# Gram rows in three blocks of two parts, with half of the equal rows copied on VectorE, the values evacuated by ScalarE and x kept by GpSimd

## Chip, cores and metric

The kernel runs on one core of a Trainium2 chip. The metric is the device time of one execution in microseconds, the lower the better. Where the profile is read, times are microseconds from the start of its span. Engines: PE is TensorE, DVE is VectorE, ACT is ScalarE, POOL is GpSimd, SP is SyncE, which here issues nearly all DMAs.

## What is computed

Four conditioned layers, each added to x. x is 16 batches of 256 tokens of 256 features; a style of 128 numbers per batch gives each batch its own weights. In numpy's manner, cut to what matters:

```python
# layer 0: attention between the 16 heads of one token, 16 features a head
kx = modulated_linear(x, s, k_aff, k_w, k_b).reshape(B, N, 16, 16)
scores = einsum('bnhd,bnjd->bnhj', kx, kx) / sqrt(16)
o = einsum('bnhj,bnjd->bnhd', softmax(scores), kx).reshape(B, N, 256)
x = x + modulated_linear(o, s, o_aff, o_w, o_b)
# layer 1: modulated linear, demodulated, clipped
x = x + clip(modulated(x) * d + b1, -256, 256)
# layer 2: low rank, gated, with a residual of its own
x = x + (relu(x @ w_down[b]) @ w_up[b] + x)
# layer 3: a 256x256 weight per batch, product of U[b] (256x30) and V (30x256)
x = x + x @ (U[b] @ V) + u_last[b] @ V
```

## The kernel before

The batches are taken two at a time in eight steps (i = 0 to 7, 512 tokens each, features on partitions). Each engine has an instruction list written out by hand in program order: a part that sets up weights and tables, then `body(s, stages)` for each step. In a step the attention of pair s (stage B) runs beside layers 0 to 3 of the pair before it (stage C), beside the preparation of the pair after it (K, P: its keys and their parts) and of the one behind that (X: its x transposed). All waits are on semaphores. There is no scheduler: the order of the lists and the waits decide everything.

The scores need f32 accuracy from bf16 products. So VectorE and GpSimd split the keys into three bf16 parts, h, m and l (`split_high` L739, `residue` L490 on GpSimd, `split_middle` L744, `split_low` L749). SP copies the parts into `gram`, a left and a right operand, where each of the 16 features of a head stands on its own partition rows: row g + 6d of a side holds part g of feature d, six parts a side by the strings

```python
LEFT_PARTS = "hhhmml"
RIGHT_PARTS = "lmhhmh"
```

so that one product over 96 rows sums h·l, h·m, h·h, m·h, m·m and l·h. That makes twelve DMAs of 264 KB a step, `gram<-part_h`, `gram<-part_m`, `gram<-part_l` (L373). Two more rows, 96 and 97, hold a mask that keeps the two batches apart; SP writes them once for each of the two buffers (`mask_rows`, L346).

The rest of an attention step, in four quarters n: `scores` (PE, L1019), `shift` by the row maximum (DVE, L758 and L761), `exponent` (ACT, L600), `row_sums` (DVE, L768 and L771), `normalise` (POOL, L483), `transpose` of 32x32 blocks (DVE, L778), `spread_diagonal` into a block diagonal (ACT, L611), `values` (PE, L1035), `o_evacuate` from PSUM to `o_rows` (DVE, L790). When all four quarters are there, SP copies `o_rows` into `o_t` by four DMAs (L406), since the tokens must get back onto the free axis; `project_o` (PE, L1065) of the next body waits for the last of them. Behind it come `add_l0` (DVE, L798), `layer1` (PE, L1075), `evacuate_l1` (ACT, L619), `add_l1` (DVE, L805 and L807), the low rank layers and `out_sb`.

Beside it, near the end of a body: `keep_x` (DVE, L730, two instructions) keeps 2(x + bias) in `x_res` for the residual; `x_evacuate` (ACT, L577) overwrites `x_t` behind it, and waits for it; `prepare_a` (DVE, L723, four instructions) makes the key weights of the pair behind the next, which `project_keys` (PE, L997) needs; `modulate` (POOL, L496, two instructions) makes the weights of layers 0 and 1, `modulate_low_rank` (POOL, L507 to L514) those of layer 2. In the set-up GpSimd also zeroes `diag` (L555). The decoder product (PE, L1006) goes through DRAM: SP stores it to `u_dram` and `decoder_in` (L326, L329) loads it back as `um_pad` and `ybias` in step 0, for GpSimd's L540, L542 and L549 and TensorE's `inner_matrices` ahead of project_o(0).

On SP a step is: load x, `spread` (keys stored to DRAM, the gram copies, then keys_v loaded back at L386), decoder_in in step 0, the four o_t copies, the gates, the output of the pair before.

## Time and profile before

| | |
|---|---|
| Three runs | 335.21 us median, 329.67 to 338.76 |
| The profiled execution | 327.81 us, its span 326.1 us |
| Granted TensorE clock, mean over the span | 0.898 of full speed |
| Busy: PE, DVE, ACT, POOL | 76%, 64%, 49%, 39% |
| Mean busy share of the DMA engines in q1 | 73.5% |
| gram copies | 96 of 264 KB |

A share of busy time is a mean over the set-up (to about 45 us), step 0 (to 94.5), seven stretches from one project_o to the next, and a tail of 23 us. The rows below are from these places. An instruction's time in a row includes what it waits for a resource after it has been started, so a long one isn't always a large one.

### The profile page before, as it was taken

Reading aid. Unit: us, or ns where it says so; the run is one execution under the profiler, and the core shown is the slowest. Engines: PE = TensorE matmul, PEld = TensorE weight load, DVE = VectorE, ACT = ScalarE, POOL = GpSimd, SP = SyncE. Lnnn points to the kernel's source line nnn. Section 1 sums busy time; section 2 is a strip of 40 time slices with the busy share of each in tenths; the row PEclk is TensorE's granted clock in tenths of the full one; section 3 lists DMA queues with packets and bytes.
Section 4 is the critical chain, followed back from the end, with each engine's and each line's share of the span. In section 5 each row is a group of like instructions: output and inputs, shape, how many; then the busy total and the mean of one; then the engine's idle time right before and its main releaser. Section 6 shows DMA issues by size and latency. Waiting matters only on the chain.

```text
span 326.1 us, 9377 instructions
## 1 busy us (share of the span) xinstructions
PE 248.2 (76%) x3981; PEld 190.8 (59%) x3981; DVE 209.5 (64%) x356; ACT 160.3 (49%) x278; POOL 128.7 (39%) x136
## 2 busy tenths in 40 slices
PE   2859964547489887987989798889799786865773
PEld 1715853326258676766867685767578575633552
DVE  0207366964049986997897799779869972951220
ACT  1513307540336747484755657485748543671021
POOL 8420315240871518152742545171529423440300
PEclk9876895755989999999999999999999995989798
DMA  6985987797698438996997899699979956004301
GB/s 171 390 222 147 221 188 197 166 249 155 119 243 205 146 50 245 224 252 109 284 228 181 195 252 236 129 259 226 235 132 238 251 118 156 4 0 60 119 0 64
DMA packets 62360, 57.60 MB, mean 177 GB/s; under 512 B 27008, under 2 KB 47536, under 8 KB 62190
## 3 DMA queue, kind: packets, MB, share of 16 engines
q1 hardware_dynamic: 62062, 56.78, 73.5%
q8 instruction: 31, 0.51, 0.7%
q0 software_dynamic: 256, 0.22, 0.2%
q14 instruction: 11, 0.09, 0.1%
HBM read 17.79 MB, written 8.92 MB: 82 GB/s over the span
## 4 chain that ended last, share of the span: by engine, by line
PE 35%; SPq 16%; DVE 13%; DMA 13%; issue 10%; ACT 7%; POOL 4%; ACTq 0%; POOLq 0%; DVEq 0%
DMA o_t<-o_rows 10%; PE psum L1065 10%; SPq L299 7%; PE psum L1075 6%; PE psum L1035 6%; ACT diag L611 6%; SPq L406 5%; PE psum L1019 3%; DVE o_rows L790 3%; PE psum L1116 3%; DMA gram<-part_l 3%; SPq L373 3%; PE psum L1085 2%; DVE z L761 2%; DVE row_max L758 2%
## 5 line engine op out<-in xcount | busy, mean ns | idle before, releaser
L611 ACT ACTIVATE diag<-z_t 32x512 f32<-32x512 f32 x128 | 80.2, 626 | 25.5 <-DVE z_t L778 23.0
L483 POOL TENSOR_TENSOR z<-z,row_inv 128x512 f32<-128x512 f32 x32 | 34.3, 1074 | 117.8 <-DVE row_inv L771 117.8
L600 ACT ACTIVATE z<-z 128x512 f32<-128x512 f32 x32 | 20.2, 631 | 73.7 <-DVE z L761 73.7
L1035 PE MATMUL psum<-diag,keys_v 128*16 128x128 f32 x1024 | 36.8, 293 | 18.8 <-ACT diag L611 18.6
L1019 PE MATMUL psum<-gram 98*32 98x32 bf16 x2048 | 38.4, 246 | 14.2 <-DMA gram<-part_l 6.4
L1019 PEld LDWEIGHTS psum<-gram 98*32 98x32 bf16 x2048 | 35.2, 158 | 20.8 <-issue 12.6
L1065 PE MATMUL psum<-o_t,w_mod 128*128 128x256 f32 x128 | 33.2, 418 | 16.7 <-DMA o_t<-o_rows 15.5
L1035 PEld LDWEIGHTS psum<-diag,keys_v 128*16 128x16 f32 x1024 | 28.1, 112 | 27.7 <-ACT diag L611 18.7
L1065 PEld LDWEIGHTS psum<-o_t,w_mod 128*128 128x128 f32 x128 | 26.1, 209 | 23.9 <-DMA o_t<-o_rows 18.1
L790 DVE COPY o_rows<-psum 128x512 f32<-128x512 f32 x32 | 33.5, 1048 | 7.1 <-PE psum L1035 6.6
L997 PE MATMUL psum<-x_t,w_mod 128*128 128x256 f32 x128 | 34.9, 433 | 0.4 <-DVE w_mod L897 0.4
L496 POOL TENSOR_TENSOR w_mod<-w_t,table_c 128x1024 f32<-128x1024 f32 x16 | 30.0, 1898 | 4.9 <-DVE x L807 4.9
L1075 PE MATMUL psum<-x,w_mod 128*128 128x256 f32 x128 | 29.8, 386 | 1.0 <-DVE x L798 1.0
L997 PEld LDWEIGHTS psum<-x_t,w_mod 128*128 128x128 f32 x128 | 27.4, 219 | 5.3 <-issue 0.4
L798 DVE SCALAR_TENSOR_TENSOR x<-psum,table_c,x_res 128x256 f32<-128x256 f32 x32 | 14.0, 479 | 25.6 <-PE psum L1065 24.7
L778 DVE STREAM_TRANSPOSE z_t<-z 128x512 f32<-128x512 f32 x32 | 22.5, 703 | 10.9 <-POOL z L483 10.9
L758 DVE TENSOR_REDUCE row_max<-psum 128x16 f32<-128x512 f32 x32 | 21.4, 669 | 12.6 <-PE psum L1019 12.6
L1075 PEld LDWEIGHTS psum<-x,w_mod 128*128 128x128 f32 x128 | 23.7, 190 | 4.9 <-DVE x L798 1.4
L768 DVE TENSOR_REDUCE row_sum<-z 128x16 f32<-128x512 f32 x32 | 21.7, 679 | 5.9 <-ACT z L600 4.9
L619 ACT ACTIVATE y<-psum,bias,table_c 128x256 f32<-128x256 f32 x32 | 16.3, 558 | 15.0 <-PE psum L1075 14.9
L761 DVE TENSOR_TENSOR z<-psum,row_max 128x512 f32<-128x512 f32 x32 | 22.1, 692 | 1.1
L490 POOL TENSOR_TENSOR rest<-keys,part_h 128x1024 f32<-128x1024 f32 x8 | 17.1, 2134 | 11.3 <-DVE part_h L739 11.3
(115 smaller groups left out, 326.7 us busy)
## 6 DMA issues: line engine op xcount, KB each, us to landing
gram<-part_h SPq DMA_DIRECT2D x48, 264.0 KB, 5.7
gram<-part_m SPq DMA_DIRECT2D x32, 264.0 KB, 7.3
gram<-part_l SPq DMA_DIRECT2D x16, 264.0 KB, 8.0
x_in<-in_x_dram SPq DMA_DIRECT2D x8, 512.0 KB, 5.3
keys_dram<-keys SPq DMA_DIRECT2D x32, 128.0 KB, 5.8
keys_v<-keys_dram SPq DMA_DIRECT2D x8, 512.0 KB, 3.5
o_t<-o_rows SPq DMA_DIRECT2D x32, 128.0 KB, 4.2
out_dram<-out_sb SPq DMA_DIRECT2D x8, 512.0 KB, 4.5
```

The source lines that it names most:

```text
L299: sp.dma_start(dst, src).then_inc(s, 16)
L483: pool.tensor_tensor(z[:, b], z[:, b], row_inv[:, b, :].unsqueeze(2).to_broadcast([P, GC, 32]), ALU.mult).then_inc(norm_done, 1)
L496: pool.tensor_tensor(w_mod[n][:, :, :, :], w_t[:, n].unsqueeze(1).to_broadcast([P, NB, KC, F]), styles.unsqueeze(3).to_broadcast([P, NB, K ...
L611: act.activation(diag[r, b, :, r], z_t[r, b], ACT.Copy).then_inc(diag_done, 1)
L758: dve.tensor_reduce(row_max[:, b, :], scores, AX_X, ALU.max).then_inc(max_done, 1)
L761: dve.tensor_tensor(z[:, b], scores, row_max[:, b, :].unsqueeze(2).to_broadcast([P, GC, 32]), ALU.subtract).then_inc(z_done, 1)
L790: dve.tensor_copy(dst, src).then_inc(o_ev, 1)
L997: last = mm(pa[:, o, N * b:N * (b + 1)], w_mod[0][:, b, c, o * P:(o + 1) * P], x_t[:, c, N * b:N * (b + 1)], start=(c == 0), stop=(c == KC ...
L1019: last = mm(psum[32 * q:32 * q + 32, SC + n % 2, 32 * g:32 * g + 32], left[:, :, q * G + grp], right[:, :, q * G + grp], start=True, stop= ...
L1035: last = mm(psum[32 * c:32 * c + D, OB + n % 2, P * r:P * (r + 1)], keys_v[:, s.par, :, c * GC + n * 4 + r], diag[:, n % 2, c * 4 + r, :], ...
L1065: last = mm(rest_banks(c)[:, o, N * b:N * (b + 1)], w_mod[1][:, b, k, o * P:(o + 1) * P], src, start=(k == 0), stop=(k == KC - 1))
L1075: last = mm(rest_banks(c)[:, o, N * b:N * (b + 1)], w_mod[2][:, b, k, o * P:(o + 1) * P], x1[:, k, N * b:N * (b + 1)], start=(k == 0), sto ...
```

## The change

It has six parts.

1. `gram` holds three blocks of 32 rows instead of six interleaved parts. A block has two parts, row 32b + r + 2d part r of feature d. Left blocks are hm, hm, hl, right ones hm, mh, lh: the same six products. Left blocks 0 and 1 and right block 0 are equal, so DMA writes only left block 0 (2 copies, counted on `ld_pair`), right block 1 and both blocks 2 (6 copies, on `ld_gram`). Eight DMAs instead of twelve.
2. VectorE makes the two equal blocks from left block 0: `double`, four copies of 32 x 4224 bf16 elements (half of the heads of one block each). The first waits for `ld_pair`; `scores(s, 0)` waits for all four.
3. `o_evacuate` moves to ScalarE in steps 0 to 6: quarters 0 and 1 behind evacuate_l1, quarter 2 behind the last diagonal, quarter 3 behind x_evacuate. In step 7 VectorE keeps it.
4. `keep_x` moves to GpSimd, between the last normalise and modulate. The first one stays on VectorE.
5. The mask of buffer 0 is copied by GpSimd, one instruction a side, behind the first residue, each behind the other, and ahead of the zeroing of diag; that of buffer 1 is still copied by SP, in its set-up part.
6. On SP, keys_v is loaded behind the four o_t copies instead of ahead of them (ahead of decoder_in too, in step 0). In the set-up the middle and low parts of the first keys come straight behind the high one.

```diff
-LEFT_PARTS = "hhhmml"
-RIGHT_PARTS = "lmhhmh"
+LEFT_PARTS = ("hm", "hm", "hl")
+RIGHT_PARTS = ("hm", "mh", "lh")
+LOADED = {"h": ((0, 0, 0), (0, 2, 0), (1, 1, 1), (1, 2, 1)), "m": ((0, 0, 1), (1, 1, 0)), "l": ((0, 2, 1), (1, 2, 0))}
...
@@ SP, spread
                 for c, done in (("h", h_done), ("m", m_done), ("l", l_done)):
                     sp.wait_ge(done, split)
-                    for side, order in enumerate((LEFT_PARTS, RIGHT_PARTS)):
-                        for g, o in enumerate(order):
-                            if o == c:
-                                sp.dma_start(gram[g:PARTS * D:PARTS, a.par, side], part[c][:, :, :, :])\
-                                    .then_inc(ld_gram[a.par], 16)
+                    for side, block, row in LOADED[c]:
+                        landed = ld_pair if (side, block) == (0, 0) else ld_gram
+                        sp.dma_start(gram[32 * block + row:32 * block + 32:2, a.par, side], part[c][:, :, :, :])\
+                            .then_inc(landed[a.par], 16)
...
@@ POOL
+            def keep_x(a):
+
+                pool.wait_ge(xt_ev, a.i + 1)
+                for c in range(KC):
+                    pool.tensor_scalar(x_res[:, a.par, c, :], x_t[:, c, :], biases[:, 4, c:c + 1], 2.0, ALU.add, ALU.mult)\
+                        .then_inc(res_done, 1)
...
             residue(Step(0, 0, 0))
+            pool.wait_ge(r1_done, 1)
+            for side in range(2):
+                wait(pool, mask_placed, side)
+                rows = mask[96:98, side, :].rearrange("p (t n) -> p t n", t=NB)
+                pool.tensor_copy(gram[96:98, 0, side, :, :, 0:N], rows.unsqueeze(1).to_broadcast([2, H, NB, N]))\
+                    .then_inc(mask_placed, 1)
+            pool.wait_ge(mask_placed, 2)
             pool.wait_ge(su_dem, 2)
             pool.memset(diag[:, :, :, :], 0.0).then_inc(diag_zero, 1)
...
@@ ACT
+            def o_evacuate(s, n):
+
+                k = CH * s.i + n
+                act.wait_ge(av_mm, k + 1)
...
+                act.activation(o_rows_of(n), values_of(n), ACT.Copy).then_inc(o_ev, 1)
...
@@ DVE
+            def double(a, n):
+
+                dve.wait_ge(ld_pair[a.par], 16 * 2 * (a.uses + 1))
+                half, to = n % 2, n // 2
+                h = slice(H // 2 * half, H // 2 * (half + 1))
+                dst = gram[0:32, a.par, 1, h] if to == 0 else gram[32:64, a.par, 0, h]
+                dve.tensor_copy(dst.rearrange("p h t m -> p (h t m)"),
+                                gram[0:32, a.par, 0, h].rearrange("p h t m -> p (h t m)")).then_inc(doubled, 1)
...
@@ PE, scores
                 if n == 0:
                     pe.wait_ge(ld_gram[s.par], 16 * PLACED * (s.uses + 1))
+                    pe.wait_ge(doubled, 4 * (s.i + 1))
                 if s.i == 0 and n == 0:
-                    pe.wait_ge(ld_mask[0], 16 * 2 * NB)
+                    pe.wait_ge(mask_placed, 2)
```

VectorE's list at the end of a body, steps 1 to 5, behind the last row sums. Before:

```order
L771 RECIPROCAL row_inv<-row_sum 128x16
L790 COPY o_rows<-psum 128x4x4x32
L778 STREAM_TRANSPOSE z_t<-z 128x512
L790 COPY o_rows<-psum 128x4x4x32 x2
L730 TENSOR_SCALAR x_res<-x_t,biases 128x512 x2
L723 TENSOR_SCALAR w_mod<-w_t,table_a 128x256 x4
L790 COPY o_rows<-psum 128x4x4x32
L758 TENSOR_REDUCE row_max<-psum 128x16
```

The same place now, where L829 is the reciprocal, L807 the new copies inside `gram`, L771 prepare_a and L816 the row maximum of the next pair:

```order
L829 RECIPROCAL row_inv<-row_sum 128x16
L807 COPY gram<-gram 32x4224
L836 STREAM_TRANSPOSE z_t<-z 128x512
L807 COPY gram<-gram 32x4224 x3
L771 TENSOR_SCALAR w_mod<-w_t,table_a 128x256 x4
L816 TENSOR_REDUCE row_max<-psum 128x16
```

Six instructions (four evacuations, two keep_x) are gone from between the row sums and the next row maximum, and four copies within SBUF stand there.

GpSimd's list from the first residue to the end of step 0's weights. Before:

```order
L490 TENSOR_TENSOR rest<-keys,part_h 128x1024
L555 MEMSET diag 128x4096
L483 TENSOR_TENSOR z<-z,row_inv 128x512 x2
L490 TENSOR_TENSOR rest<-keys,part_h 128x1024
L483 TENSOR_TENSOR z<-z,row_inv 128x512 x2
L496 TENSOR_TENSOR w_mod<-w_t,table_c 128x1024 x2
```

Now, where L584 are the mask's copies and L514 is keep_x:

```order
L507 TENSOR_TENSOR rest<-keys,part_h 128x1024
L584 COPY gram<-mask 2x32x256 x2
L588 MEMSET diag 128x4096
L500 TENSOR_TENSOR z<-z,row_inv 128x512 x2
L507 TENSOR_TENSOR rest<-keys,part_h 128x1024
L500 TENSOR_TENSOR z<-z,row_inv 128x512 x2
L514 TENSOR_SCALAR x_res<-x_t,biases 128x512 x2
L520 TENSOR_TENSOR w_mod<-w_t,table_c 128x1024 x2
```

Two copies of 8192 elements a partition stand ahead of the zeroing, and keep_x stands ahead of the w_mod pair; in later steps the end of the list reads the same.

SP's list in step 0. Before:

```order
L356 DMA keys_dram<-keys 16x32x64 x2
L346 DMA gram<-mask 2x16x256 x4
L373 DMA gram<-part_h 16x8x1056 x6
L373 DMA gram<-part_m 16x8x1056 x4
L356 DMA keys_dram<-keys 16x32x64 x2
L373 DMA gram<-part_l 16x8x1056 x2
L386 DMA keys_v<-keys_dram 128x1024
L326 DMA um_pad<-u_dram 128x16x30 x2
L329 DMA ybias<-u_dram 30x8x1 x2
L406 DMA o_t<-o_rows 128x2x128 x4
```

Now, with L382 the gram copies, L338 and L341 decoder_in, L421 o_t and L401 keys_v:

```order
L368 DMA keys_dram<-keys 16x32x64 x2
L382 DMA gram<-part_h 16x8x1056 x4
L382 DMA gram<-part_m 16x8x1056 x2
L368 DMA keys_dram<-keys 16x32x64 x2
L382 DMA gram<-part_l 16x8x1056 x2
L338 DMA um_pad<-u_dram 128x16x30 x2
L341 DMA ybias<-u_dram 30x8x1 x2
L421 DMA o_t<-o_rows 128x2x128 x4
L401 DMA keys_v<-keys_dram 128x1024
```

The mask rows went to the set-up, four gram copies are gone, and keys_v, which waits until the keys have landed in DRAM, moved from ahead of decoder_in to behind o_t.

## Rows read from the trace of the kernel before

**Rows 1.** Sums by stretch: us, busy time per engine, clock, DMA share, GB/s.
```profile
94.50:124.36 29.86, 25.87 (x484) 20.95 (x484) 24.73 (x41) 17.29 (x31) 10.71 (x12) 1.00 0.63 142
...
272.99:302.83 29.84, 20.64 (x205) 14.53 (x205) 13.73 (x23) 12.54 (x22) 8.92 (x10) 0.88 0.24 49
```
**Rows 2.** Chain that ended last, end of one stretch: start, us, what.
```profile
205.86 0.61 SPq L406
...
209.15 4.22 DMA o_t<-o_rows
```
**Rows 3.** Timeline of VectorE in that step: start, us, what, idle before.
```profile
198.21 0.99 DVE L790 COPY o_rows<-psum 128x512 f32<-128x512 f32 x1
199.45 0.71 DVE L778 STREAM_TRANSPOSE z_t<-z 128x512 f32<-128x512 f32 x1 [0.26 <-POOL z L483]
...
202.12 1.69 DVE L730 TENSOR_SCALAR x_res<-x_t,biases 128x512 f32<-128x512 f32 x2
203.72 1.13 DVE L723 TENSOR_SCALAR w_mod<-w_t,table_a 128x256 f32<-128x256 f32 x4
...
206.86 0.69 DVE L758 TENSOR_REDUCE row_max<-psum 128x16 f32<-128x512 f32 x1 [1.03 <-PE psum L1019]
...
215.55 0.88 DVE L798 SCALAR_TENSOR_TENSOR x<-psum,table_c,x_res 128x256 f32<-128x256 f32 x2 [0.98 <-PE psum L1065]
```
**Rows 4.** Timelines of TensorE and ScalarE in that step.
```profile
207.80 3.72 PE L997 MATMUL psum<-x_t,w_mod 128*128 128x256 f32 x16
213.42 2.86 PE L1065 MATMUL psum<-o_t,w_mod 128*128 128x256 f32 x12 [1.89 <-DMA o_t<-o_rows]
...
200.42 2.58 ACT L611 ACTIVATE diag<-z_t 32x512 f32<-32x512 f32 x4
203.92 1.03 ACT L577 ACTIVATE x_t<-psum 128x1024 f32<-128x1024 f32 x1 [0.92 <-DVE x_res L730]
```
**Rows 5.** Timeline of GpSimd in that step.
```profile
198.37 1.05 POOL L483 TENSOR_TENSOR z<-z,row_inv 128x512 f32<-128x512 f32 x1 [4.69 <-DVE row_inv L771]
199.38 3.75 POOL L496 TENSOR_TENSOR w_mod<-w_t,table_c 128x1024 f32<-128x1024 f32 x2
```
**Rows 6.** Timelines of VectorE and GpSimd where both move data in SBUF.
```profile
90.58 0.63 DVE L739 CAST part_h<-keys 128x1024 bf16<-128x1024 f32 x1
90.74 1.36 POOL L483 TENSOR_TENSOR z<-z,row_inv 128x512 f32<-128x512 f32 x1 [1.68 <-DVE row_inv L771]
...
247.32 1.32 POOL L507 TENSOR_TENSOR w_down<-down_sb,down_row 128x128 f32<-128x128 f32 x2
247.40 0.94 DVE L744 CAST part_m<-rest 128x1024 bf16<-128x1024 f32 x1
```
**Rows 7.** Groups of instructions: busy us, mean ns, idle before.
```profile
L667 ACT ACTIVATE out_sb<-psum 128x512 f32<-128x512 f32 x16 | 8.7, 599 | 6.2 <-PE psum L1116 6.2
L805 DVE TENSOR_SCALAR y<-y 128x512 f32<-128x512 f32 x16 | 6.5, 405 | 4.3 <-ACT y L619 4.3
```
**Rows 8.** Timelines of GpSimd, VectorE and TensorE in the set-up.
```profile
19.88 2.12 POOL L490 TENSOR_TENSOR rest<-keys,part_h 128x1024 f32<-128x1024 f32 x1 [8.20 <-DVE part_h L739]
38.30 3.51 POOL L555 MEMSET diag<- 128x4096 f32 x1 [16.30 <-PE psum L978]
...
26.13 1.22 DVE L911 COPY o_rows<-psum 128x1024 f32<-128x1024 f32 x1
...
30.70 1.97 PE L1006 MATMUL psum<-gram,cond_t 128*32 128x512 f32 x16
45.81 2.31 PE L1019 MATMUL psum<-gram 98*32 98x32 bf16 x128 [2.56 <-DMA gram<-part_l]
```
**Rows 9.** Timelines of SP's queue and GpSimd in step 0.
```profile
67.51 1.30 SPq L373 DMA_DIRECT2D gram<-part_l  x2
74.56 2.84 SPq L326 DMA_DIRECT2D um_pad<-u_dram  x2
...
65.20 3.75 POOL L496 TENSOR_TENSOR w_mod<-w_t,table_c 128x1024 f32<-128x1024 f32 x2
82.09 0.21 POOL L540 TENSOR_TENSOR table_c<-ybias,b_dec_c 128x8 f32<-128x8 f32 x1 [13.15 <-DMA ybias<-u_dram]
```

More of the change, by code:

```diff
@@ L76, in cond_resid_kernel @@
     GAIN = 1.0 / float(S) ** 0.5
-    PARTS = len(LEFT_PARTS)
-    PLACED = len(LEFT_PARTS) + len(RIGHT_PARTS)
+    PARTS = 2 * len(LEFT_PARTS)
+    PLACED = sum(len(at) for at in LOADED.values()) - 2
     NDEC = w_dec.shape[1]
@@ L189, in cond_resid_kernel @@
         ld_keys = [sem(f"ld_keys{p}") for p in range(2)]
+        ld_pair = [sem(f"ld_pair{p}") for p in range(2)]
+        doubled = sem("doubled")
         ld_gram = [sem(f"ld_gram{p}") for p in range(2)]
@@ L280, in by_batch, with values_of, o_rows_of @@
             return m[:, :, :].rearrange("p k (t n) -> p k t n", t=NB)
+        def values_of(n):
+            return psum[:, OB + n % 2, :].rearrange("p (r q h) -> p r q h", r=4, q=4)
+        def o_rows_of(n):
+            return o_rows[:, :, :, n * 4:n * 4 + 4].rearrange("p h (t q) r -> p r q (h t)", t=2)
         def steps(eng, body):
@@ L350, in spread @@
             def spread(a):
-                evacuated, read, split, stored = 4 * (a.i + 1), CH * (a.i - 1), a.i + 1, 64 * (a.uses + 1)
+                evacuated, read, split = 4 * (a.i + 1), CH * (a.i - 1), a.i + 1
                 sp.wait_ge(keys_ev, evacuated)
@@ L383, in spread, with load_values @@
                     sp.dma_start(rows_dram, row_sb[0:B, :]).then_inc(st_rows, 16)
+                    sp.wait_ge(mask_done, 2)
+                    sp.wait_ge(su_u, UCH)
+                    mask_rows(1)
+            def load_values(a):
+                read, stored = CH * (a.i - 1), 64 * (a.uses + 1)
                 sp.wait_ge(st_keys[a.par], stored)
@@ L431, in _ @@
             load(down_sb[:, :, :], down.rearrange("(k p) h -> p k h", p=P), ld_g)
[L432 to L433 removed]
             sp.wait_ge(part_pads, 3)
             spread(Step(0, 0, 0))
+            load_values(Step(0, 0, 0))
             decoder_out()
@@ L527, in body @@
                     normalise(s, 3)
+                if "P" in stages:
+                    keep_x(following(s))
                 if "B" in stages:
@@ L660, in body @@
                     spread_diagonal(s, 3)
+                    o_evacuate(s, 2)
                 if "X" in stages:
                     x_evacuate(following(following(s)))
+                if "B" in stages and not ends:
+                    o_evacuate(s, 3)
                 if "C" in stages:
@@ L738, in split_high @@
                     dve.wait_ge(ld_gram[before.par], 16 * PLACED * (before.uses + 1))
+                    dve.wait_ge(ld_pair[before.par], 16 * 2 * (before.uses + 1))
                 dve.tensor_copy(tokens_of("h"), by_batch(keys)).then_inc(h_done, 1)
@@ L784, in o_evacuate @@
                 if n == 0:
-                    wait(dve, ld_o, 64 * s.i)
-                    if s.i == 0:
-                        dve.wait_ge(st_u, 16 * 5)
-                src = psum[:, OB + n % 2, :].rearrange("p (r q h) -> p r q h", r=4, q=4)
-                dst = o_rows[:, :, :, n * 4:n * 4 + 4].rearrange("p h (t q) r -> p r q (h t)", t=2)
-                dve.tensor_copy(dst, src).then_inc(o_ev, 1)
+                    dve.wait_ge(o_ev, k)
+                    dve.wait_ge(ld_o, 64 * s.i)
+                dve.tensor_copy(o_rows_of(n), values_of(n)).then_inc(o_ev, 1)
             def add_l0(c, o):
@@ L863, in body @@
                     row_sums(s, 3)
-                    o_evacuate(s, 0)
+                if "P" in stages:
+                    double(a, 0)
+                if "B" in stages and not ends:
                     transpose(s, 3)
-                if "B" in stages and not ends:
-                    o_evacuate(s, 1)
-                    o_evacuate(s, 2)
+                if "P" in stages:
+                    for n in range(1, 4):
+                        double(a, n)
                 if ends:
@@ L871, in body @@
                     o_evacuate(s, 3)
-                if "P" in stages:
-                    keep_x(a)
                 if "X" in stages:
                     prepare_a(following(a))
-                if "B" in stages and not ends:
-                    o_evacuate(s, 3)
                 if "S" in stages:
@@ L903, in _ @@
             split_high(first)
+            split_middle(first)
+            split_low(first)
             dve.wait_ge(ld_w, 16 * 4)
@@ L915, in _ @@
             dve.tensor_scalar(aff_t[:, 2, :], psum[:, 1, 0:F], GAIN, None, ALU.mult).then_inc(su_aff, 1)
-            split_middle(first)
-            split_low(first)
             prepare_a(following(first))
@@ L921, in _ @@
             dve.tensor_copy(columns(table_c, 8), by_step(style[:, 4:6, :])).then_inc(su_tab, 1)
+            for n in range(4):
+                double(first, n)
             demodulations(1)
```

16 lines of the change are left out of this document (11 added, 5 removed).

## Prediction, made before the changed kernel was run

> **What bounds the kernel now.** I first read the sums by stretch, cut where project_o starts: seven stretches of about 29.8 us from 94.50 to 302.83, with TensorE at its full granted clock and 26 us busy, VectorE at 24 to 25 [rows 1]. No engine is full, so the chain of waits comes next. At the end of a stretch it runs through the last evacuation of the values, SP's issues of the four o_t copies from 205.86 and 4.22 us until the last has landed at 213.37 [rows 2]. Then project_o starts, after TensorE has stood idle for 1.89 us [rows 4]. So a stretch is what leads up to the last o_rows, plus 7.6 us of issue and landing. But VectorE waits only 0.98 us for project_o [rows 3]: a second loop, through VectorE, is nearly as long. That loop I follow below, from the end of the last row sums (198.2) to the same place a stretch later.
>
> **Two engines that exclude each other.** The timelines of VectorE and GpSimd side by side show it. The two keep_x instructions of VectorE take 1.69 us in the step, 202.12 to 203.81 [rows 3], and finish 0.68 behind the end of GpSimd's w_mod pair at 203.13 [rows 5] — the first of the two only begins to move when that pair is through. The normalisation on GpSimd, 1.05 alone [rows 5], took 1.36 at 90.74, when the cast that began at 90.58 was in its way [rows 6]. And it goes by turns: at 247.40 a cast asks while the first of two GpSimd instructions runs; it gets in between them and the pair takes 1.32 [rows 6]. 
>
> **The change, part by part.**
>
> *Four gram copies by DMA fewer in each step.* They relieve the queue, but the path that sets the end has o_t's 7.6 us, not gram's landing: TensorE's wait for part_l is followed by 1.89 us for o_t. Worth 0; this cover is all of it. keys_v, moved behind o_t on SP, is needed some 9 us later: 0. down_row and up_row come one issue later, hidden too.
>
> *Evacuation on ScalarE.* A 128x512 copy out of PSUM takes 0.60 there when it writes a dense row [rows 7]; VectorE's took 1.0 for this strided target [rows 3], the upper bound. I take 0.65. It stands behind the diagonal copies and x_evacuate (1.03) [rows 4], so the last starts no earlier than these allow.
>
> *Four copies of 4224 bf16 elements on 32 partitions.* No row has one. VectorE's clamp moves 512 f32 elements in 0.405 [rows 7], of which about 0.1 is start: 0.6 ns an element, or 6.7 bytes per ns. By bytes a copy takes 8448/6.7 = 1.26 with start less overlap 1.2; by elements 2.5. No row here has such a copy; by this rule the sum below would stay as it is.
>
> *keep_x on GpSimd*: two instructions of 512 elements between the rate of its memset (3.51 for 4096, so 0.45) [rows 8] and of its two-input operation (1.05). I take 0.8. w_mod, 3.75 for two, now comes behind them [rows 5].
>
> *The loop.* In the step shown: copy 0 at 198.2 to 199.4. The normalisation, at 198.37 before, waits for it: 199.4 to 200.4. The transposition (0.71) to 201.1, ScalarE's diagonal (2.58) to 203.7 instead of 203.0 [rows 3, 4]; then 0.65, x_evacuate 1.03 and 0.65: last o_rows at about 206.0, against 205.86 before. So what ScalarE saves, the blocked normalisation eats. By turns: keep_x to 201.2, copy 1 to 202.3, keep_x to 203.1, copy 2 to 204.2, w_mod to 206.0, copy 3 to 207.1, w_mod to 209.0, and VectorE's four w_mod of prepare_a (1.13 before, ending at 204.85) to about 209.9. Hence TensorE's scores begin at 207.1 and project_keys (3.72) [rows 4] at 209.9; project_o at 213.7, 0.3 late. But shift, at 206.86 before [rows 3], is 3.0 late. Everything behind it on VectorE (row sums, the cast of part_h, add_l0, the middle part) is late by that, less the idle 0.98 and some 0.1 more. So a full loop is 11.7 (198.2 to 209.9) and 20.1, the 21.2 from shift to the next row sums less 1.1: 31.7 against 29.9. That is +1.8 in each of steps 2 to 5; step 1 pays only +0.4 since nothing was late before it; step 6 has no prepare_a, +0.9. **Sum of the steps: +8.5.**
>
> *Start.* The mask is now copied by GpSimd, two instructions of 8192 elements that wait for each other. At the memset's rate 7.1 us each; at that of residue (2.12 for 1024) 17 us each [rows 8]. I take 7.1: one input, no arithmetic. The Trainium skill, GPSIMD Engine Reference, section "Elementwise — side-by-side cycle accounting", has 1.03 cycles an element for such bodies at 1.2 GHz, an estimate of 7.0; by its rule for two inputs (about 2.5) the sum would be some 20 us larger. Residue ends at 22.0; the middle cast goes first to 22.7, mask 1 to 29.8; the low part, held up, to 31.0; mask 2 to 38.1. keep_x(first) on VectorE waits for it, 0.9, then the evacuation of the decoder, 1.22 [rows 8]: 40.2. Only then can TensorE's second decoder half start, at 30.70 before. From there TensorE was busy without a gap until 43.25 (the scores at 45.81 had waited 2.56): 12.55. So the first scores come at 52.8, not 45.81, +7.0; the first four copies stand ahead of demodulations, +0.3. **+7.3.** Nothing covers this; if the masks' work did not block VectorE, it would be -2.5 instead.
>
> *Step 0.* decoder_in stood behind keys_v: GpSimd had waited 13.15 us until 82.09 for ybias [rows 9]. Now SP issues it right behind part_l, whose issues ended at 68.81 and come 8 x 0.65 = 5.2 earlier (four copies, four masks); with the 7.5 from issue (74.56) to landing that gives about 71. GpSimd's tail, w_mod included, ends by the turns above at 75.2 instead of 68.95, and 0.5 goes for prepare_a: the block starts at 75.7 + 0.5 = 76.2 instead of 82.09, and inner_matrices and project_o(0) hang on it. **-5.9.**
>
> Together 7.3 - 5.9 + 8.5 = **+9.9 us**. The profiled execution took 327.81 (span 326.1), so 337.7 on its scale. The three runs shown lie at 329.67 to 338.76, mean 334.5; the profiled one is below all. Added to that mean: **344 us**.
>
> **Rivals.** *No loop lengthened (24%).* VectorE's copies might go through back to back; with keep_x at 0.45 both are through before copy 1, w_mod comes last, shift isn't late. Then start and step 0 remain: +1.4, less 0.2 a step: 331 to 339. Against it: the turns in rows 6. If keep_x is at 0.8, back-to-back copies hold up its second half until 206.4, hence x_evacuate and the last o_rows to 208.1: +2 a step, no better than my forecast.
>
> *Faster (13%).* The exclusion holds only while wide instructions use the partitions in question; 2 and 32 partitions don't block. Start -2.5, step 0 -6.5 (tail not stretched, DMA sets it), steps -0.3 each: -11, 324. The rows show the exclusion only for 128 partitions. 
>
> *Much slower (13%).* Copies at 2.5 (four times 1.3, so +5 a step, about +30) or masks at 17 us (+20): 360 to 375.
>
> **How the numbers follow.** Forecast (50%): 338 to 352, from keep_x 0.45 to 1.05, the evacuation 0.65 to 1.0 and the run-to-run spread. I leave out the much slower and the faster case's lower half: 328 to 354. A measurement of this kernel can tell 2%, 6.7 us. Slower by over 2%: most of the forecast and all of the much slower, 0.57; faster 0.12; same 0.31.
>
> **What would show it.** In the new profile: VectorE gram<-gram at 1.2 mean, the later three longer by waiting; GpSimd gram<-mask at 7.1, and part_l ending at 31; first scores near 53; the normalisation behind copy 0 above 1.1 mean; prepare_a ending 11.7 behind the last row sums; stretches of 31.5 from step 2 on with TensorE idle over 5 us in each. If stretches stay at 29.8 with TensorE waiting for o_t alone, the loop is wrong; if part_l ends at 24, the start is.

## The result, and the profile after

| | before | after |
|---|---|---|
| Median of four runs (range) | 334.76 us (329.67 to 338.76) | 341.61 us (339.39 to 342.74) |
| The profiled execution's span | 326.1 us | 339.8 us |
| Granted TensorE clock, mean | 0.898 | 0.863 |
| Busy: PE, DVE, ACT, POOL | 76%, 64%, 49%, 39% | 76%, 74%, 55%, 55% |
| DMA share in q1 | 73.5% | 59.9% |

The changed kernel takes 1.0377 of the time before (95% interval 1.0299 to 1.0455): it is slower. Ratios here come from undisturbed runs alone (none over 1.5% above the fastest of its kernel), while medians are those of all runs. The quotient of the two medians is 1.020: the kernel before spreads widely, from 327 to 348 us over 62 further runs, so it matters which of its runs stand for it.

The sums by stretch, as in [rows 1]. The first line is step 0, from the first scores to the first project_o, the others run from one project_o to the next:

```profile
core 0: us, PE busy (x) PEld busy (x) DVE busy (x) ACT busy (x) POOL busy (x), PEclk, DMA share, GB/s
53.87:98.47 44.60, 26.28 (x546) 19.35 (x545) 35.81 (x47) 24.65 (x39) 26.00 (x18) 0.62 0.74 154
98.47:129.19 30.72, 27.52 (x484) 22.22 (x485) 26.32 (x37) 18.88 (x31) 14.84 (x12) 0.94 0.53 113
129.19:160.24 31.05, 27.33 (x486) 21.93 (x484) 27.95 (x40) 22.30 (x38) 20.06 (x15) 0.95 0.70 166
160.24:192.97 32.73, 28.71 (x485) 22.86 (x484) 29.10 (x41) 23.38 (x39) 20.40 (x16) 0.90 0.70 170
...
286.75:315.19 28.44, 19.43 (x208) 14.24 (x204) 13.98 (x24) 14.41 (x25) 9.98 (x11) 0.92 0.28 60
```

The first scores begin at 53.87 instead of 45.81 (+8.1). Step 0 takes 44.6 instead of 48.7 (-4.1). From there to the end it is 241.3 instead of 231.6 (+9.7): five stretches of 30.9 to 32.7 instead of 29.4 to 30.2, a first one 0.9 longer, a last one 1.4 shorter, a tail 1.3 longer. Sum: +13.7. VectorE is busy for 26 to 29 us of each of the first six where it was 24 to 25.

The chain that ended last, by engine and by line, no longer has SP's queue and o_t in front (they held 16% and 10% of the chain before), but VectorE and its copies:

```profile
DVE 41%; PE 23%; issue 14%; POOL 8%; ACT 6%; DMA 4%; SPq 2%; ACTq 0%; POOLq 0%; DVEq 0%
DVE gram L807 10%; PE psum L1121 6%; PE psum L1052 6%; POOL z L500 5%; DVE z L819 5%; DVE row_max L816 5%; DVE w_mod L771 4%; DMA o_t<-o_rows 3%; POOL rest L507 3%; DVE x L862 3%; ACT z L633 3%; DVE row_sum L826 2%; DVE y L961 2%; ACT diag L644 2%; DVE y L860 2%
```

One step's tail, VectorE's timeline first and GpSimd's behind it, answers to [rows 3] and [rows 5]:

```profile
143.90 0.25 DVE L829 RECIPROCAL row_inv<-row_sum 128x16 f32<-128x16 f32 x1
144.07 1.18 DVE L807 COPY gram<-gram 32x4224 bf16<-32x4224 bf16 x1
146.19 0.71 DVE L836 STREAM_TRANSPOSE z_t<-z 128x512 f32<-128x512 f32 x1 [0.94 <-POOL z L500]
146.83 5.72 DVE L807 COPY gram<-gram 32x4224 bf16<-32x4224 bf16 x3
152.58 2.68 DVE L771 TENSOR_SCALAR w_mod<-w_t,table_a 128x256 f32<-128x256 f32 x4
155.18 0.68 DVE L816 TENSOR_REDUCE row_max<-psum 128x16 f32<-128x512 f32 x1
```

```profile
144.23 1.93 POOL L500 TENSOR_TENSOR z<-z,row_inv 128x512 f32<-128x512 f32 x1 [4.69 <-DVE row_inv L829]
146.14 2.43 POOL L514 TENSOR_SCALAR x_res<-x_t,biases 128x512 f32<-128x512 f32 x2
148.54 5.78 POOL L520 TENSOR_TENSOR w_mod<-w_t,table_c 128x1024 f32<-128x1024 f32 x2
```

The normalisation is issued at 144.23, inside copy 0, and takes 1.93 where it took 1.05. It does its work only after 145.25. Three copies of 1.2 last 5.72, two products of 1.87 last 5.78. Own times added up, three copies 3.5, two keep_x 1.4 and two products 3.7, make 8.6 us, and they lie between 146.1 and 154.3: hardly one of them moves while another does. shift begins 11.0 us behind the end of the reciprocal (144.15); before it was 8.7.

The groups by line over the whole run (GpSimd's L500 has a mean of 1267 ns, its mask copies one of 7708):

```profile
L807 DVE COPY gram<-gram 32x4224 bf16<-32x4224 bf16 x32 | 52.9, 1674 | 0.3
...
L520 POOL TENSOR_TENSOR w_mod<-w_t,table_c 128x1024 f32<-128x1024 f32 x16 | 44.1, 2776 | 4.7 <-DVE x L862 4.7
...
L663 ACT ACTIVATE o_rows<-psum 128x512 f32<-128x512 f32 x28 | 28.8, 1084 | 6.7 <-PE psum L1091 6.3
```

The set-up, GpSimd's mask copies and behind them VectorE's and TensorE's timelines, answers to [rows 8]:

```profile
22.93 15.48 POOL L584 COPY gram<-mask 2x8192 bf16<-2x8192 bf16 x2
```

```profile
23.62 7.91 DVE L798 TENSOR_TENSOR part_l<-rest,part_m 128x1024 bf16<-128x1024 f32 x1
31.46 7.46 DVE L961 COPY y<-diag 128x256 f32<-128x256 f32 x2
38.84 0.87 DVE L778 TENSOR_SCALAR x_res<-x_t,biases 128x512 f32<-128x512 f32 x2
39.63 1.22 DVE L966 COPY o_rows<-psum 128x1024 f32<-128x1024 f32 x1
```

```profile
38.98 1.12 PE L1016 MATMUL psum<-ident,y 128*128 128x128 f32 x4 [10.95 <-DVE y L961]
```

part_l, 1.2 us of work, lasts 7.91 behind mask 1, and the permutation of the output weights (L961, 0.67 for both when nothing is in the way) 7.46 behind mask 2. TensorE waits 10.95 us for that permutation. The decoder's evacuation at 39.63 stood at 26.13 before [rows 8].

### The profile page after: what moved, and what is told of

Read it like the earlier page. It is cut to its first block, busy times and chain, and to the rows that moved or that the text cites. A ratio compares the mean times of both kernels' runs of the same rounds, so it can differ in the third digit from the quotient of the medians.

```text
span 339.8 us, 9378 instructions
## 1 busy us (share of the span) xinstructions
PE 257.8 (76%) x3981; PEld 199.0 (59%) x3981; DVE 250.6 (74%) x346; ACT 187.2 (55%) x306; POOL 185.6 (55%) x152
## 3 DMA queue, kind: packets, MB, share of 16 engines
q1 hardware_dynamic: 57318, 48.06, 59.9%
## 4 chain that ended last, share of the span: by engine, by line
DVE 41%; PE 23%; issue 14%; POOL 8%; ACT 6%; DMA 4%; SPq 2%; ACTq 0%; POOLq 0%; DVEq 0%
DVE gram L807 10%; PE psum L1121 6%; PE psum L1052 6%; POOL z L500 5%; DVE z L819 5%; DVE row_max L816 5%; DVE w_mod L771 4%; DMA o_t<-o_rows 3%; POOL rest L507 3%; DVE x L862 3%; ACT z L633 3%; DVE row_sum L826 2%; DVE y L961 2%; ACT diag L644 2%; DVE y L860 2%
## 5 line engine op out<-in xcount | busy, mean ns | idle before, releaser
L500 POOL TENSOR_TENSOR z<-z,row_inv 128x512 f32<-128x512 f32 x32 | 40.5, 1267 | 90.4 <-DVE row_inv L829 90.4
L807 DVE COPY gram<-gram 32x4224 bf16<-32x4224 bf16 x32 | 52.9, 1674 | 0.3
L1052 PE MATMUL psum<-x_t,w_mod 128*128 128x256 f32 x128 | 45.9, 536 | 6.0 <-DVE w_mod L771 6.0
L520 POOL TENSOR_TENSOR w_mod<-w_t,table_c 128x1024 f32<-128x1024 f32 x16 | 44.1, 2776 | 4.7 <-DVE x L862 4.7
L1052 PEld LDWEIGHTS psum<-x_t,w_mod 128*128 128x128 f32 x128 | 35.4, 284 | 14.3 <-issue 6.7
L663 ACT ACTIVATE o_rows<-psum 128x512 f32<-128x512 f32 x28 | 28.8, 1084 | 6.7 <-PE psum L1091 6.3
L1131 PE MATMUL psum<-x,w_mod 128*128 128x256 f32 x128 | 29.8, 386 | 1.1 <-DVE x L853 1.0
```

Source lines behind the costliest of these rows:

```text
L500: pool.tensor_tensor(z[:, b], z[:, b], row_inv[:, b, :].unsqueeze(2).to_broadcast([P, GC, 32]), ALU.mult).then_inc(norm_done, 1)
L520: pool.tensor_tensor(w_mod[n][:, :, :, :], w_t[:, n].unsqueeze(1).to_broadcast([P, NB, KC, F]), styles.unsqueeze(3).to_broadcast([P, NB, K ...
L663: act.activation(o_rows_of(n), values_of(n), ACT.Copy).then_inc(o_ev, 1)
L807: dve.tensor_copy(dst.rearrange("p h t m -> p (h t m)"), gram[0:32, a.par, 0, h].rearrange("p h t m -> p (h t m)")).then_inc(doubled, 1)
L1052: last = mm(pa[:, o, N * b:N * (b + 1)], w_mod[0][:, b, c, o * P:(o + 1) * P], x_t[:, c, N * b:N * (b + 1)], start=(c == 0), stop=(c == KC ...
L1131: last = mm(rest_banks(c)[:, o, N * b:N * (b + 1)], w_mod[2][:, b, k, o * P:(o + 1) * P], x1[:, k, N * b:N * (b + 1)], start=(k == 0), sto ...
```

## Experiments

Each is against the kernel named. Twelve kernels ran; medians of 3 to 10 runs.

**The mask of buffer 0 by DMA again.** The changed kernel with this:

```diff
+            sp.wait_ge(mask_done, 2)
+            mask_rows(0)
             sp.wait_ge(part_pads, 3)
             spread(Step(0, 0, 0))
...
-            for side in range(2):
...
-                pool.tensor_copy(gram[96:98, 0, side, :, :, 0:N], rows.unsqueeze(1).to_broadcast([2, H, NB, N]))\
-                    .then_inc(mask_placed, 1)
```

> The changed kernel, with the mask rows of gram's first buffer loaded by SP's four DMAs again (as before) instead of two GpSimd copies. Theory A (VectorE and GpSimd exclude each other, so the mask copies push VectorE's low part and the decoder's evacuation back): part_l of the set-up ends near 24 instead of 31.5, TensorE's second decoder half starts near 31, first scores near 46 to 47 instead of 53.9, the whole run 7 to 8 us shorter, about 334. Rival (the set-up is late for another reason, such as the split moved ahead of the permutation, or the copies of gram ahead of the demodulations): the first scores stay above 52 and the time near 341.

332.47 us, ratio to the kernel before 1.0048 (0.9988 to 1.0107). VectorE's timeline and TensorE's first scores:

```profile
21.84 1.23 DVE L793 TENSOR_TENSOR part_l<-rest,part_m 128x1024 bf16<-128x1024 f32 x1
23.68 0.67 DVE L956 COPY y<-diag 128x256 f32<-128x256 f32 x2 [0.61 <-DMA diag<-in_L_cond_weight_dram]
```

```profile
45.49 2.31 PE L1070 MATMUL psum<-gram 98*32 98x32 bf16 x128 [1.52 <-DVE eps_t L755]
```

part_l takes 1.23 and ends at 23.1, the first scores are back at 45.5, TensorE's transposition of the permuted weights follows at 27.95 without a wait, and the run is 9.1 us shorter by the medians. The two mask copies cost 8 us, all of it through VectorE. With them gone, the rest of the change comes out even with the kernel before, although its stretches still average 31.4 us up to the sixth.

**The doubles by four more DMAs.** The changed kernel with two more `gram` rows sets each for h and m in `LOADED`, and without `double`:

```diff
-LOADED = {"h": ((0, 0, 0), (0, 2, 0), (1, 1, 1), (1, 2, 1)), "m": ((0, 0, 1), (1, 1, 0)),
+LOADED = {"h": ((0, 0, 0), (0, 2, 0), (1, 1, 1), (1, 2, 1), (1, 0, 0), (0, 1, 0)),
+          "m": ((0, 0, 1), (1, 1, 0), (1, 0, 1), (0, 1, 1)),
```

> The changed kernel, with the four gram<-gram copies of VectorE in each step made by four more DMAs from part_h and part_m (12 in all, as before); masks, ScalarE's evacuation, keep_x on GpSimd and SP's order stay as changed. Theory A (the copies and their turns with GpSimd set the loop): the tail from the end of the last row sums to shift falls from 11.0 us to about 6 to 7, the stretches from 31.0 mean to at most 29.9, the set-up 1 to 2 shorter: 8 to 11 us less, 331 to 334. Rival (ScalarE's evacuation at 1.08 instead of 0.65, or keep_x on GpSimd, is what lengthens the step): stretches stay at 31, the time at 340 or more. Rival (four fewer DMAs had been worth something that is now lost): stretches above 30.5.

335.29 us, ratio 0.9966 (0.9895 to 1.0036): by the medians 6.3 us less than the changed kernel (by the ratios 4%), where I expected 8 to 11. The stretches average 30.4 up to the sixth instead of 31.4. In two of them something else is now late. TensorE's timeline at the end of the second stretch:

```profile
151.80 2.29 PE L1069 MATMUL psum<-gram 98*32 98x32 bf16 x128 [2.66 <-DMA gram<-part_l]
```

In the fourth this wait is 3.35 us. In these two, shift begins 10.4 and 11.1 us behind the reciprocal, in the other four 7.8 to 9.0. These two take 31.1 and 31.7 us, the three whose clock stays at full 29.5 to 30.6. The clock falls in both of the long ones too, so how much of their length is the wait alone isn't shown. With twelve copies a step the last part lands 8.7 us behind its issue (median); with eight it is 6.1. So the four DMAs saved do bring the parts in earlier (by 1.9 us against the kernel before, where it is 8.0), but the scores of the changed kernel wait for the copies instead.

**w_mod of GpSimd cut to 8 of 256 columns.** The changed kernel with

```diff
+                w = F if c.i == 0 else 8
-                pool.tensor_tensor(w_mod[n][:, :, :, :], ...
+                pool.tensor_tensor(w_mod[n][:, :, :, 0:w], ...
```

> The changed kernel, with GpSimd's two w_mod products of the steps after the first cut to 8 of 256 columns (it leaves out the other columns, so the values that project_o and layer1 use there are those of step 0). Everything on VectorE is as in the changed kernel. Theory A (turns with GpSimd): the four copies of VectorE come back to back at 1.2 each, mean of gram<-gram about 1.25 instead of 1.67, the tail from the last row sums to shift falls from 11.0 to about 7 us, the stretches from 31.0 to 29.5 to 30, as TensorE then waits for o_t alone: 5 to 8 us less, 334 to 337. Rival B (the copies' own time of 4.8 us on VectorE is the whole loss, GpSimd isn't in it): tail and time unchanged within 1 us.

340.47 us, ratio 1.0235 (1.0014 to 1.0457). Copies and tail on VectorE's timeline:

```profile
147.43 4.07 DVE L808 COPY gram<-gram 32x4224 bf16<-32x4224 bf16 x3
151.53 1.14 DVE L772 TENSOR_SCALAR w_mod<-w_t,table_a 128x256 f32<-128x256 f32 x4
152.89 0.69 DVE L817 TENSOR_REDUCE row_max<-psum 128x16 f32<-128x512 f32 x1 [0.22 <-PE psum L1076]
...
159.76 0.83 DVE L789 CAST part_h<-keys 128x1024 bf16<-128x1024 f32 x1 [0.84 <-ACT keys L628]
164.06 0.88 DVE L854 SCALAR_TENSOR_TENSOR x<-psum,table_c,x_res 128x256 f32<-128x256 f32 x2 [3.47 <-PE psum L1122]
```

Nothing of VectorE's was edited, yet three copies take 4.07 instead of 5.72 and shift comes 8.1 us behind the reciprocal instead of 11.0. The waiting for turns is shown. But the time hardly moved (334 to 337 us were expected): VectorE now waits 3.47 us for project_o. The path over o_t was right behind, with stretches of 30.6 and 30.8 at full clock.

**The same, with ScalarE's fourth evacuation ahead of x_evacuate.**

```diff
                     o_evacuate(s, 2)
+                    o_evacuate(s, 3)
                 if "X" in stages:
                     x_evacuate(following(following(s)))
-                if "B" in stages and not ends:
-                    o_evacuate(s, 3)
```

> The experiment with the small w_mod products (which leaves out 248 of 256 columns of w_mod after the first step), and on ScalarE the fourth evacuation of the values ahead of x_evacuate. There VectorE had waited 3.47 us for project_o and the stretches were 31.1 on average although the tail had shrunk to 8.1 us. Theory: back-to-back copies hold up keep_x, keep_x holds up x_evacuate, and that the last o_rows; with the order turned the last o_rows come 1 to 2 us earlier and the stretches fall to 29.3 to 30: 6 to 9 us less than the 340.5 of that experiment, 332 to 334. Rival (o_t's landing isn't what sets project_o, but TensorE's project_keys after the late x_t): x_t gets 1 us later still, stretches stay at 31 or grow, 340 or more.

338.73 us over three runs that lie 8 us apart; the ratio, 1.0161 (0.977 to 1.0553), decides nothing. The profiled execution, by stretch, does:

```profile
98.78:128.51 29.73, 26.04 (x484) 20.93 (x485) 23.92 (x39) 20.86 (x34) 12.54 (x14) 1.00 0.52 107
128.51:158.40 29.89, 26.14 (x484) 20.94 (x485) 25.06 (x40) 23.17 (x38) 16.81 (x16) 1.00 0.73 176
158.40:188.20 29.80, 26.25 (x484) 21.03 (x485) 24.81 (x40) 22.81 (x38) 16.52 (x16) 1.00 0.76 176
```

The last o_rows ends 7.8 us behind the reciprocal instead of 8.5, and these three stretches are as short as those of the kernel before; the next one, at a clock of 0.95, took 31.6. The reason that I had written down was partly wrong, though. keep_x ended at 149.2 in the run without this edit, x_evacuate began at 151.0: it wasn't held up by keep_x. What made o_rows late there was the blocked normalisation, two evacuations of 1.1 and x_evacuate between them.

**TensorE's idle time filled.** In the changed kernel the granted clock falls to its lower level (1.2 instead of 2.4 GHz) once in each of the first six stretches, behind the 1.8 to 2.0 us in which TensorE stands idle for the copies. project_keys then takes 5.0 to 6.4 us instead of 3.7. Is that why the stretches are long? Extra products into a bank that the scores overwrite, eight in one run and four in another (`range(4)`):

```diff
+                if n == 0 and s.i > 1:
+                    pe.wait_ge(z_done, CH * s.i - 1)
+                    for k in range(8):
+                        mm(psum[:, SC, 0:256], w_t[:, 0, 0, 0:P], w_t[:, 0, 1, :], start=True, stop=True)
```

> The changed kernel, with eight extra 128x128x256 products of TensorE ahead of the first scores of each later step, in the 2.0 us in which it stands idle waiting for the copies; they write a bank that the scores then overwrite. Theory D (the granted clock falls to its lower level once in each stretch, and project_keys at 5.0 to 6.4 us instead of 3.7 sets the stretch): with TensorE busy there the clock stays at its higher level, project_keys takes 3.7 again, and 1.0 to 1.5 us of each of six stretches comes back: 6 to 8 us less, 334. Theory A (the loop over VectorE and the landing of o_t at about 160.0 set project_o, the slower project_keys ends just with it): at most 2 us less, 339 to 342, even if the clock stays up.

> The changed kernel with four extra products (1.9 us) ahead of the first scores of each later step, half as many as in the run whose TensorE kept its higher clock but whose scores came 1.9 us later. They fit into the 2.0 us in which TensorE waits for the copies. Theory A (the loop over VectorE and GpSimd sets the stretch, 31.2 to 31.4 from one last reciprocal to the next): stretches of 31.2 to 31.5 at the higher clock throughout, against 31.4 on average with the drops; 339 to 341.6. Theory D (the drops of the clock are what makes the stretches longer than before): stretches fall to 29.8 to 30.3, 332 to 335.

Eight: 343.51 us, ratio 1.0372 (1.0272 to 1.0472). The products took 3.72 us, not 2, and put the scores off by 1.9. Four: 340.57 us, ratio 1.0318 (1.0226 to 1.0411). The stretches with four:

```profile
128.49:159.83 31.34, 28.25 (x492) 22.36 (x492) 28.18 (x40) 22.52 (x38) 20.07 (x15) 1.00 0.72 169
159.83:191.27 31.44, 28.28 (x492) 22.37 (x493) 28.27 (x40) 22.61 (x38) 20.07 (x15) 1.00 0.69 166
191.27:222.66 31.39, 28.24 (x493) 22.32 (x493) 28.21 (x40) 22.59 (x38) 20.07 (x15) 1.00 0.68 167
```

The clock is full in each, and each still takes 31.4. With the wait filled the drops are gone, and by the medians they had cost 1 us of the run. The loop over VectorE sets the stretch.

**o_rows written densely.** The changed kernel; the values behind it stand in another order:

```diff
-                act.activation(o_rows_of(n), values_of(n), ACT.Copy).then_inc(o_ev, 1)
+                dense = o_rows.rearrange("p h x g -> p (h x g)")[:, 512 * n:512 * n + 512]
+                act.activation(dense, psum[:, OB + n % 2, :], ACT.Copy).then_inc(o_ev, 1)
```

> The changed kernel, with ScalarE writing the values to o_rows densely (512 in a row on each partition) instead of in strided order, so the values behind them are in a wrong order. Disputed price: 1.08 us a piece where 0.65 was foretold. If the strided target is the reason: 0.60 to 0.65 a piece; if the source in PSUM or a contention is: 1.0 or more. For the time theory A expects next to nothing: the last o_rows come about 0.9 us earlier, but the loop over VectorE stays at 31.3, so 339 to 341.6. If o_t's landing set the stretches, they would fall to 30.4 and the time by 6 us to 335.

343.09 us, ratio 1.0396 (1.0276 to 1.0515). ScalarE's group by line:

```profile
L664 ACT ACTIVATE o_rows<-psum 128x512 f32<-128x512 f32 x28 | 16.8, 600 | 9.3 <-PE psum L1092 9.0
```

0.600 us instead of 1.084: the strided target is the whole difference. The time didn't fall (339 to 341.6 were expected), which again speaks for the loop over VectorE. Stretches 2 and 4 to 6 take 30.4 to 31.4; the third takes 36.05, with a stop of 3.48 us inside the scores that the profile puts down to nothing, and I can't say what it was.

**Parts of the change on the kernel before.** First SP's order alone (keys_v behind o_t, `decoder_in` therefore ahead of it); then `decoder_in` first but keys_v still ahead of o_t; then the changed kernel without its copies, that is the second with ScalarE's evacuation and GpSimd's keep_x. The second's edit:

```diff
                 if s.i == 0:
                     decoder_in()
+                if "P" in stages:
+                    load_values(following(s))
                 if "B" in stages:

                     sp.wait_ge(o_ev, CH * (s.i + 1))
```

where load_values is what stood at the end of spread; the first puts the same two lines behind the o_t copies.

> The kernel before with one part of the change alone: SP loads keys_v behind the four o_t copies (in step 0 therefore behind decoder_in, too). By the prediction step 0 gets 5 to 6 us shorter and the move of keys_v costs nothing: 329 against 334.8. Rival (keys_v, 512 KB, leaves the time in which the DMA engines have nothing to do and comes into the stretch in which out_dram, x_in, keys_dram and gram are moved, so gram's last part lands 1 us later and the scores wait for it): step 0 gains 5, six stretches lose 0.5 to 1 each, 332 to 335.

> The kernel before with decoder_in ahead of the load of keys_v, which stays ahead of o_t in every step. Both theories: step 0 is 5 us shorter (GpSimd's wait for ybias from 13.2 to about 8), the other stretches are as before at 29.8: 329 to 330, 1.5% faster than before. Should the six microseconds be lost again (another wait in step 0, such as the load of keys_v that now comes later), the time stays at 334.

> The changed kernel without its copies: masks by DMA, the doubles by four more DMAs, keys_v ahead of o_t again (behind decoder_in in step 0). So it is the kernel before with decoder_in first, the evacuation on ScalarE and keep_x on GpSimd. Theory A (only the copies, their turns and the place of keys_v cost): first scores near 46, step 0 43 to 44, stretches of 29.0 to 29.8, 323 to 329, at or below the kernel before with decoder_in first. Rival (ScalarE's evacuation at 1.08 instead of 0.65 each, behind the diagonal copies, delays the last o_rows): stretches of 30.3 or more, 333 or more.

331.04 us, ratio 0.9821 (0.9722 to 0.9919); 330.69 us, 0.9857 (0.9763 to 0.9951); 333.09 us, 1.0007 (0.9945 to 1.0068). The first two agree, so the place of keys_v costs nothing, and decoder_in first is worth 3 us by the medians. Step 0 is 3.4 to 3.5 shorter, not 5 to 6. SP's queue in the second shows why:

```profile
68.63 6.53 SPq L326 DMA_DIRECT2D um_pad<-u_dram  x2
75.20 1.60 SPq L329 DMA_DIRECT2D ybias<-u_dram  x2
```

Issued at once behind gram's copies, um_pad's two take 6.53 us to issue where they took 2.84 [rows 9], and ybias frees GpSimd at 79.8, only 2.3 us earlier (1.8 as seen from the first scores). The other half of the gain is TensorE's clock. inner_matrices in the kernel before, and behind it in the second of these kernels:

```profile
88.11 2.85 PE L1045 MATMUL psum<-x,gcols 128*128 128x480 f32 x4 [4.41 <-POOL x L549]
90.74 2.54 PE L1047 MATMUL psum<-x,ones 128*128 128x480 f32 x4
```

```profile
85.78 1.88 PE L1051 MATMUL psum<-x,gcols 128*128 128x480 f32 x4 [2.77 <-POOL x L555]
87.49 1.77 PE L1053 MATMUL psum<-x,ones 128*128 128x480 f32 x4
```

The granted clock fell to 0.50 in the first pair and was full in the second, and project_o(0) follows 4.7 us behind the start of inner_matrices instead of 6.4.

The third kernel missed what I expected, 323 to 329 us. Moving the evacuation and keep_x off VectorE brought nothing and, by the medians, lost 2.4 us (by the ratios 1.5%). The rival that I had named isn't shown by it either: where the clock is full, or nearly, its stretches take 29.8, 29.7 and 30.6 us against 29.7, 29.5 and 30.1 in the second kernel, and the last o_rows comes 7.9 to 8.1 us behind the reciprocal against 7.8 to 8.0. Its other three take 31.5 to 32.6, all with drops of the clock. Where the 2.4 us come from stays open.

This kernel also bears on what the copies cost. With the masks by DMA, the kernel that has VectorE's copies took 332.47 us, and this one, without them, 333.09, each 0.3% to 0.4% below the kernel before as it ran beside them. The first has the whole loop, with shift 11.0 us behind the reciprocal, and yet loses nothing by it. In the profiled executions its stretches average 31.4 us and those of this one 31.1, here by the drops of the clock. By the medians the copies and their turns cost 6.3 us with the masks on GpSimd and nothing with the masks by DMA. Why the two differ isn't shown.

**The clock in the kernel before.** The second of these kernels, by stretch, where its stretches are uneven:

```profile
120.14:149.62 29.48, 26.05 (x485) 20.84 (x485) 24.51 (x41) 17.98 (x32) 13.20 (x13) 1.00 0.91 214
149.62:180.72 31.10, 28.03 (x484) 22.21 (x484) 25.13 (x41) 18.32 (x33) 13.98 (x14) 0.95 0.90 211
...
210.80:243.59 32.79, 27.30 (x485) 22.13 (x485) 24.02 (x41) 18.50 (x34) 12.98 (x13) 0.95 0.82 190
```

Here TensorE stands idle for up to 3.3 us ahead of project_o, and the three middle stretches well below full clock are 1.6 to 3.3 us longer than the shortest. The wait alone doesn't bring a drop, though. The profiled execution of the kernel before has such waits of 1.7 to 3.1 us at the end of each of its first four stretches, with the clock at full throughout:

```profile
124.36 3.72 PE L1065 MATMUL psum<-o_t,w_mod 128*128 128x256 f32 x16 [3.08 <-DMA o_t<-o_rows]
```

I filled that wait:

```diff
                     wait(pe, out_ev, 2 * c.i)
+                    for k in range(4):
+                        mm(rest_banks(c)[:, 0, 0:256], w_t[:, 0, 0, 0:P], w_t[:, 0, 1, :], start=True, stop=True)
+                pe.wait_ge(ld_o, 64 * (c.i + 1))
+                pe.wait_ge(wo_done, c.i + 1)
```

> The kernel before with decoder_in ahead of keys_v (as in the run that measured 330.7), and with four extra products ahead of project_o, in the 1.9 to 3.3 us in which TensorE waits for the landing of o_t. In that run three stretches of 31.1 to 32.8 had the clock below its full level, the others took 29.5 to 30.1. If the clock stays at its higher level: all stretches near 29.8, 325 to 327. If the drops come all the same, or the extra products delay project_o: 330 or more.

325.56 us, four runs within 0.9 us, ratio 0.9879 (0.9799 to 0.9959). All middle stretches are at 29.6 to 30.6, the last is 26.4 instead of 29.5, while step 0 is 49.3 instead of 45.2. The median is 5.1 us below that of the same kernel without the products. What they take away is the long runs: the ten without them lie from 324.2 to 335.3 us, three of them at 324.2 to 326.2, and the ratio without them, 0.9857, is no worse than this one. It computes the same as the kernel before and as the changed one, and is faster than both. With the products left out ahead of the first project_o:

> The kernel before with decoder_in first and the four extra products ahead of project_o, except ahead of the first project_o. In the run that had them there too (325.56) the first project_o came 49.3 us behind the first scores, against 45.2 without them: the products began late, at the lower clock, took 2.00 us and lay on the path. Expected: step 0 at 45 to 47.5, the other stretches at 29.6 to 30.6 with the higher clock, 321.5 to 324.5. If those 4 us were chance and not the products: 325 to 326 again. If the clock falls in the second stretch now: 326 to 328.

325.74 us (322.4 to 327.47), ratio 0.9695 (0.9597 to 0.9793), where 321.5 to 324.5 was expected. Step 0 took 46.8 instead of 49.3, but in the profiled execution two stretches took 31.4 and 31.3, at 0.95 and 0.89 of full clock, the products notwithstanding. I can't rank the two.

## Why the prediction held, and where it didn't

- **The exclusion and its turns: shown.** Normalisation, keep_x, copies and w_mod came in the order foretold, the normalisation at 1.93, copies 1 to 3 at 1.26, 1.56 and 2.94 with 1.18 of their own. The run with a small w_mod gave VectorE 2.9 us back without an edit to it. 2 and 32 partitions block as 128 do, so the rival "faster" is out. The Trainium skill, SBUF — State Buffer, section "Who interferes with whom", calls the shared port pair an exclusive lock for the whole instruction. The trace agrees: part_l, 1.2 us of work, lasts 7.91 behind a mask copy of 7.7.
- **Copy at 1.2, masks at 7.1:** 1.18 and 7.7. The rival "much slower" is out.
- **ScalarE's evacuation at 0.65: wrong.** 1.084, above even my upper bound of 1.0. I had priced a strided target by a row with a dense one. It is why the last o_rows comes 8.3 behind the reciprocal, not 7.8, and why the o_t path lay so close behind the loop.
- **Loop of 31.7:** 31.4 at full clock. prepare_a ended 11.1 behind the last row sums instead of 11.7. With the drops of the clock, which I had not foretold, the steps cost +9.7 on the spans instead of +8.5. Against the usual run of the kernel before, which has drops of its own, they cost less: with the masks undone, the loop still there and step 0 3.5 us shorter, the run is even with it.
- **TensorE idle over 5 us in each stretch: wrong.** In stretches 2 to 5 it was 3.5 to 4 (us less PE busy), as project_keys at the lower clock filled the rest.
- **Set-up +7.3:** +8.1, the masks being 1.2 longer together; undoing them gave all of it back.
- **Step 0, -5.9: the weakest step.** It was -4.1. The start of GpSimd's block wasn't at fault. As seen from the first scores it came 7.1 us earlier (at 83.0), and the forecast, which counts its 0.5 twice, had 5.9. The 7.5 us from decoder_in's issue to its landing is no constant, as its issue alone takes 6.00 us behind gram's copies; but GpSimd had work of its own until 83.0 and didn't wait for it. It holds the gain down only in the kernels with SP's order alone. What failed is that inner_matrices and project_o(0) were to hang on the block, with prepare_a at 0.5 us. The chain of step 0 shows what it took:

```profile
76.79 4.50 DVE gram L807 x2
...
81.32 1.55 DVE w_mod L771
...
83.12 4.32 DVE w_mod L771 x3
...
87.57 6.47 PE psum L1052 x16
94.04 1.61 PE psum L1101 x4
```

prepare_a goes by turns with that block and ends at 87.4. TensorE has project_keys (L1052) ahead of inner_matrices (L1101) in its list, and at the lower clock it takes 6.47 us. So inner_matrices starts only 2.1 us earlier than before, again from the first scores. The other 2.0 of the 4.1 stood in no term of the forecast: from there to project_o(0) the clock was at its higher level and it took 4.4 us, where the kernel before took 6.4.

- **The sum and the scale: two errors that nearly cancel.** The parts gave +9.9 where the spans differ by 13.7, and the ratio of 1.0377 is worth some 12 us; the medians differ by 6.9. The profiled execution of before, 327.8 us, had all but escaped the drops of the clock. It was at full clock in five of its seven stretches, not in all as I had read, the other two being at 0.95 and 0.88. Of the 62 further runs those at a lower mean clock tend to be the longer ones (correlation -0.65). For this kernel the drops are on the path (5 us came back by the medians when the wait was filled). In the changed kernel they cost 1 us, as VectorE's loop covers them. I added the sum to the mean of the runs, 334.5, as if such drops came on top of the loop. That base is 6.7 us above the profiled execution, and the sum was 3.8 short of the difference of the spans. So 344 for 341.6 is owed in part to luck, and the size of the change, 7 us or 12 to 14, depends on which runs of the kernel before it is held against.
- **Fewer DMAs and keys_v at nothing:** shown for keys_v. For the DMAs it holds in this kernel alone: they land 2.6 us earlier, and the scores wait for copies instead.

## What to carry to other kernels

Before a copy is moved from the DMA queue to an engine, look at what the other engine does in that time: a copy in SBUF on VectorE or GpSimd cost its own time on both here, on 2 and 32 partitions too, and a long one on GpSimd (7.7 us) held up VectorE's work in SBUF for all of it. Price an instruction by a row with the same access pattern, not only the same size. And when TensorE waits 2 to 3 us once a loop on the path that sets the time, a few products into a bank that is about to be overwritten are worth a try: here they took the median from 330.7 to 325.6 us, though the best runs gained nothing. Where drops of the clock come and go, compare many runs before a part is given a price.
